# A graph layer: 36 TensorE-gathered tiles in a chunk of five turns and not 35, layer norm in ten gaps and not six

**Profile.** The page is one execution under the profiler, slowest core; times in us unless marked ns, Lnnn a source line. Parts: engine busy times, 40 slices in busy tenths (PEclk is TensorE's granted clock), DMA queues, the critical chain, the costliest instruction groups (busy, mean ns, idle before and its releaser), DMA issues.

```text
span 3501.5 us, 65232 instructions
## 1 busy us (share of the span) xinstructions
PE 3237.4 (92%) x21337; PEld 2585.3 (74%) x21337; DVE 2178.0 (62%) x2864; ACT 346.6 (10%) x526; POOL 2626.3 (75%) x2772
## 2 busy tenths in 40 slices
PE   2699999999999999999999999999999999999996
PEld 1477777777777777777777777777777777777775
DVE  6566666656656656656656656556557566566565
ACT  2001001001001001001001011011011011010001
POOL 7777777777777777777777777777777777777775
PEclk9999999999999999999999999999999999999998
DMA  7322222222222222222222222222222222222221
GB/s 184 65 53 50 54 52 56 51 51 57 51 51 56 52 51 56 51 54 52 53 53 53 52 53 53 51 55 53 51 55 54 49 55 53 52 51 55 51 53 41
DMA packets 291752, 196.28 MB, mean 56 GB/s; under 512 B 131066, under 2 KB 244929, under 8 KB 291464
## 3 DMA queue, kind: packets, MB, share of 16 engines
q0 software_dynamic: 88576, 90.88, 14.0%
q1 hardware_dynamic: 196406, 91.83, 10.4%
q10 hardware_dynamic: 6738, 13.16, 1.3%
HBM read 188.96 MB, written 6.64 MB: 56 GB/s over the span
## 4 chain that ended last, share of the span: by engine, by line
PE 26%; DMA 25%; POOL 24%; issue 13%; DVE 9%; SPq 1%; DVEq 1%; POOLq 0%; ACT 0%; ACTq 0%
POOL rows L249 24%; PE far_x L601 22%; DMA rows<-x_be,index 15%; DMA index<-src_groups 9%; DVE far_hot L588 3%; PE pre L294 2%; DVE msg L311 2%; PE win L323 2%; DVE wide_hot L612 1%; DVEq L344 1%; SPq L641 1%; DMA hT<-x_T 1%; PE far_x L603 0%; SPq L635 0%; DVE wide_hot L516 0%
## 5 line engine op out<-in xcount | busy, mean ns | idle before, releaser
L249 POOL DMA_INDIRECT rows<-x_be,index x2672 | 2529.5, 947 | 814.2 <-issue 748.7
L601 PE MATMUL far_x<-x_parts,far_hot 128*128 128x512 f32 x10920 | 2628.1, 397 | 0.0
L601 PEld LDWEIGHTS far_x<-x_parts,far_hot 128*128 128x128 f32 x10920 | 2020.7, 188 | 450.6 <-issue 4.8
L588 DVE TENSOR_TENSOR far_hot<-far_key,dve_const 128x1664 fp32r<-128x1664 int32 x455 | 855.0, 1879 | 0.0
L612 DVE TENSOR_TENSOR wide_hot<-far_x,far_mask 128x512 f32<-128x512 f32 x455 | 312.9, 688 | 641.4 <-PE far_x L603 635.1
L311 DVE TENSOR_TENSOR msg<-pre,rows 128x512 f32<-128x512 f32 x403 | 277.0, 687 | 562.8 <-DMA rows<-x_be,index 525.8
L330 ACT ACTIVATE msg<-msg 128x512 f32<-128x512 f32 x403 | 254.3, 631 | 2694.2 <-DVE msg L311 2694.2
L294 PE MATMUL pre<-We_diag,edge 64*128 64x128 f32 x3224 | 295.0, 303 | 154.6 <-DVE msg L311 154.5
L294 PEld LDWEIGHTS pre<-We_diag,edge 64*128 64x128 f32 x3224 | 216.8, 191 | 265.7 <-DVE msg L311 157.5
L618 DVE TENSOR_REDUCE rows<-wide_hot 128x64 f32<-128x512 f32 x455 | 312.3, 686 | 27.9
L323 PE MATMUL win<-onehot,msg 128*64 128x64 f32 x6448 | 281.9, 231 | 17.1 <-ACT msg L330 10.6
(11 more groups left out here) (74 smaller groups left out, 305.0 us busy)
## 6 DMA issues: line engine op xcount, KB each, us to landing
edge<-edge_groups SPq DMA_DIRECT2D x403, 128.0 KB
rows<-x_be,index POOLq DMA_INDIRECT x2672
far_key<-far_keys SPq DMA_DIRECT2D x455, 64.0 KB
index<-src_groups SPq DMA_DIRECT2D x403, 4.0 KB
x_class<-x_classes ACTq DMA_DIRECT2D x13, 256.0 KB
hT<-x_T ACTq DMA_DIRECT2D x2, 1568.0 KB, 15.0
xc<-x_chunks ACTq DMA_DIRECT2D x14, 224.0 KB
out<-y ACTq DMA_DIRECT2D x14, 224.0 KB, 2.4
```

The lines of the kernel that those rows point to most:

```text
L249: pool.indirect_dma_start(out=rows[:, s, t * D:(t + 1) * D], out_offset=None, in_=of, in_offset=bass.IndirectOffsetOnAxis(ap=index[:, s, t ...
L588: nc.vector.tensor_tensor(far_hot[:, buffer, :, :], far_key[:].unsqueeze(1).to_broadcast((P, NCLASSES, P)), class_nodes.unsqueeze(2).to_br ...
L601: nc.tensor.matmul(far_x[:, bank, :], far_hot[:, buffer, k, :], x_parts[:, part, k * CX:(k + 1) * CX], start=(k == 0 and part == 0), stop= ...
```

**Old kernel.**

| | us |
|---|---|
| median of 3 runs (3504.12 to 3506.19) | 3506.03 |
| profiled execution, its own time | 3503.32 |
| its span in the trace | 3501.5 |
| TensorE (PE) busy | 3237.4 (92%) |
| GpSimd (POOL) busy | 2626.3 (75%) |
| VectorE (DVE) busy | 2178.0 (62%) |
| ScalarE (ACT) busy | 346.6 (10%) |
| granted TensorE clock, mean | 0.995 of full |

**Computes.**

```python
def _L0_gnn_ref(x, edge_index, edge_attr, We, be, W1, b1, W2, b2, eps_gin, gamma, beta):
    # x: 12500 x 64; 412500 edges sorted by dst; edge_attr: 412500 x 32
    src, dst = (edge_index[0], edge_index[1])
    msg = jax.nn.relu(x[src] + edge_attr @ We + be)
    aggr = jax.ops.segment_sum(msg, dst, num_segments=x.shape[0])
    h = (1.0 + eps_gin) * x + aggr
    h = jax.nn.relu(h @ W1 + b1) @ W2 + b2
    h = jnp.where(h >= 0, h, NEG_SLOPE * h)
    mu = jnp.mean(h, axis=-1, keepdims=True)
    var = jnp.mean((h - mu) ** 2, axis=-1, keepdims=True)
    return (h - mu) / jnp.sqrt(var + LN_EPS) * gamma + beta
...
x = _layernorm(x + _L0_gnn_ref(x, edge_index, edge_attr_32, ...), axis=-1)
```

**Change tried.** The sixth group of each turn keeps its two far tiles; in the fourth turn of each chunk of five (turns 3, 8, ..., 63) the fourth group (q = 3) has two far tiles as well. That is 13 tiles more for TensorE, and 13 gathers fewer. The loops of SyncE, GpSimd, TensorE, ScalarE and VectorE now run over chunks of five written-out turns, and counts are carried in a `Turn`. The set-up has a sixth table of keys. VectorE's layer norm pieces of a chunk stand in ten gaps of two turns (only the reductions and roots are cut apart; the arithmetic is the same), and ScalarE's follow.

```diff
-DOUBLE = 5
-FAR_ITEMS = [(q, TG - 1) for q in range(DOUBLE)] + [(DOUBLE, TG - 2), (DOUBLE, TG - 1)]
-HOT_BUFFER = [0, 1, 0, 1, 0, 1, 2]
+EARLY, LATE = 3, 5
+EARLY_AT = 3
+TURNS_PER_CHUNK = 5
+HOT_BUFFER = {7: [0, 1, 0, 1, 0, 1, 2], 8: [0, 1, 0, 1, 0, 1, 0, 1]}
...
+EARLY_FIRST = EARLY_AT * TURN + EARLY
+EARLY_STEP = TURNS_PER_CHUNK * TURN
+NEARLY = len(range(EARLY_FIRST, NG - 1, EARLY_STEP))
...
-TABLES += [(FAR_FROM + DOUBLE, TURN, NDOUBLE, TG - 2, NFAR)]
+TABLES += [(FAR_FROM + LATE, TURN, NLATE, TG - 2, NFAR), (EARLY_FIRST, EARLY_STEP, NEARLY, TG - 2, NFAR + NLATE)]
...
+        def far_tiles(turn):
+            if turn.first_far is None:
+                return []
+            return [(q, t) for q in range(TURN) for t in range(TG - 1 - (q in turn.doubles), TG)]
+
+        def near_tiles(turn, q):
+            return TG - sum(of == q for of, _ in far_tiles(turn))
+
+        def chunk_turns(first, chunk, turns):
+            got = []
+            for i in range(turns):
+                turn = next_turn(got[-1]) if got else first
+                if i == EARLY_AT:
+                    turn = replace(turn, doubles=(EARLY, LATE), early_row=NFAR + NLATE + chunk)
+                got.append(turn)
+            return got
...
-                    with pool.Fori(FAR_TURN, TURNS) as turn:
+                    for turn in first_chunk[FAR_TURN:]:
                         for q in range(TURN):
-                            pool_group(pool, turn, q, far=True)
+                            pool_group(pool, turn, q)
+                    with pool.Fori(0, NCHUNKS - 2) as c:
+                        for turn in whole_chunk(c):
+                            for q in range(TURN):
+                                pool_group(pool, turn, q)
...
-                def finishing_turn(c, turn):
-                    group(turn, 0)
-                    group(turn, 1)
-                    group(turn, 2)
+                def finishing_turns(c, first, second):
+                    for q in range(3):
+                        group(first, q)
                     dve_leaky(dve, c)
+                    group(first, 3)
                     dve_centre(dve, c, 0)
-                    group(turn, 3)
+                    group(first, 4)
+                    dve_spread(dve, c, 0)
+                    group(first, 5)
                     dve_scaled(dve, c)
-                    group(turn, 4)
+                    group(second, 0)
                     dve_affine(dve, c)
+                    group(second, 1)
                     dve_join(dve, c)
+                    group(second, 2)
                     dve_centre(dve, c, 1)
-                    group(turn, 5)
+                    group(second, 3)
+                    dve_spread(dve, c, 1)
+                    group(second, 4)
                     dve_finish(dve, c)
+                    group(second, 5)
```

More of the change, by code:

```diff
@@ L23 @@
 from contextlib import ExitStack
+from dataclasses import dataclass, replace
 import numpy as np
@@ L70 @@
 PIECE = CX
-DOUBLE = 5
-FAR_ITEMS = [(q, TG - 1) for q in range(DOUBLE)] + [(DOUBLE, TG - 2), (DOUBLE, TG - 1)]
-PER_TURN = len(FAR_ITEMS)
-HOT_BUFFER = [0, 1, 0, 1, 0, 1, 2]
+EARLY, LATE = 3, 5
+EARLY_AT = 3
+TURNS_PER_CHUNK = 5
+HOT_BUFFER = {7: [0, 1, 0, 1, 0, 1, 2], 8: [0, 1, 0, 1, 0, 1, 0, 1]}
 HOT_BUFFERS = 3
-NEAR_TILES = [TG - sum(of == q for of, _ in FAR_ITEMS) for q in range(TURN)]
-NDOUBLE = TURNS - FAR_TURN
+NLATE = TURNS - FAR_TURN
+EARLY_FIRST = EARLY_AT * TURN + EARLY
+EARLY_STEP = TURNS_PER_CHUNK * TURN
+NEARLY = len(range(EARLY_FIRST, NG - 1, EARLY_STEP))
 FULL = NCLASSES - 1
@@ L110 @@
     (SUMMED, SUMMED2), (CENTRED, CENTRED2), (SQUARED, SQUARED2), (INVERTED, INVERTED2))
+@dataclass(frozen=True)
+class Turn:
+    n: object
+    near: tuple
+    first_far: object = None
+    doubles: tuple = ()
+    early_row: object = None
 def build(nc, x, xT, x_chunks, x_classes, src, dst, far_rows, far_cols, edges, consts, We, be, W1, b1, W2, b2,
@@ L258, in filled, with plain @@
         def filled(turn, q):
[L260 to L268, removed]
+            return 2 * turn.n + q // SLOTS + 1
+        def plain(n):
+            return Turn(n, (2 * TG * n,) * SLOTS)
@@ new lines, in far_tiles, with next_turn @@
+        def far_tiles(turn):
[4 more added lines that the diff above has]
+            return TG - sum(of == q for of, _ in far_tiles(turn))
+        def next_turn(turn):
+            near = tuple(turn.near[s] + near_tiles(turn, s) + near_tiles(turn, s + SLOTS) for s in range(SLOTS))
+            n, first_far = turn.n + 1, turn.first_far
+            if first_far is not None:
+                first_far = first_far + len(far_tiles(turn))
+            elif isinstance(n, int) and n == FAR_TURN and turn.doubles is not None:
+                first_far = 0
+            if isinstance(n, int) and n == TURNS:
+                first_far = None
+            return Turn(n, near, first_far, (LATE,))
@@ new lines, in build, with whole_chunk, left_turns @@
+        third_at = next_turn(second_chunk[-1])
+        def whole_chunk(c):
+            near = tuple(a + (b - a) * c for a, b in zip(second_at.near, third_at.near))
+            first_far = second_at.first_far + (third_at.first_far - second_at.first_far) * c
+            first = Turn(TURNS_PER_CHUNK * (c + 1), near, first_far, (LATE,))
+            return chunk_turns(first, c + 1, TURNS_PER_CHUNK)
+        def left_turns():
+            first = next_turn(whole_chunk(NCHUNKS - 3)[-1])
+            return chunk_turns(first, NCHUNKS - 1, LEFT_TURNS)
@@ L270, in at, with tail_turn, gathers @@
+        def tail_turn():
+            return next_turn(left_turns()[-1])
+        def gathers(turn, q):
+            return 16 * (turn.near[q % SLOTS] + sum(near_tiles(turn, p) for p in range(q % SLOTS, q + 1, SLOTS)))
         def at(turn, q, ahead):
             q += ahead
-            return turn + q // TURN, q % TURN
+            return (turn, q) if q < TURN else (next_turn(turn), q - TURN)
         def has_far(turn, q):
-            if not isinstance(turn, int):
-                return True
@@ L278, in has_far, with first_tile @@
-            return FAR_TURN <= turn < TURNS
+            return turn.first_far is not None
         def is_double(turn, q):
-            return q == DOUBLE and has_far(turn, q)
+            return has_far(turn, q) and q in turn.doubles
+        def first_tile(turn, q):
+            return TG - 2 if is_double(turn, q) else TG - 1
         def pe_sums(pe, turn, q, be_in_rows):
             s, u = q % SLOTS, q % PRES
-            pe.wait_ge(rows_added, TURN * turn + q + SLOTS + 1 - PRES)
+            pe.wait_ge(rows_added, TURN * turn.n + q + SLOTS + 1 - PRES)
@@ L301, in by_row_tile, with dve_rows @@
             return ap.rearrange("p (h r x) -> p h r x", h=HALVES, r=ROW_TILES)
-        def dve_rows(dve, turn, q, far, last=False):
-            g, s = TURN * turn + q, q % SLOTS
+        def dve_rows(dve, turn, q, last=False):
+            g, s = TURN * turn.n + q, q % SLOTS
             dve.wait_ge(win_ready, g + 1)
-            dve.wait_ge(gathered[s], gathers(turn, q, far) - (16 * (TG - TAIL_TILES) if last and not far else 0))
-            if far and has_far(turn, q):
+            dve.wait_ge(gathered[s], gathers(turn, q) - (16 * (TG - TAIL_TILES) if last else 0))
+            if has_far(turn, q):
                 dve.wait_ge(far_row_ready, far_index(turn, q, TG - 1) + 2)
@@ L341, in dve_add @@
         def dve_add(dve, turn, q):
-            g = TURN * turn + q
+            g = TURN * turn.n + q
             first = dve.value_load(first_int[0:1, bass.ds(g, 1)], min_val=0, max_val=N - 1)
@@ L422, in dve_spread, with dve_scale @@
                     nc.vector.tensor_reduce(sq_sum[:, norm, :], blocks(sq[:]), AX_X, ALU.add))
+        def dve_scale(dve, c, norm):
             dve.wait_ge(rooted, 2 * c + norm + 1)
@@ L449, in dve_nodes, with hot_buffer @@
             dve_centre(dve, c, 1)
+            dve_spread(dve, c, 1)
             dve_finish(dve, c)
         def far_index(turn, q, t):
-            return PER_TURN * (turn - FAR_TURN) + FAR_ITEMS.index((q, t))
+            return turn.first_far + far_tiles(turn).index((q, t))
+        def hot_buffer(turn, q, t):
+            tiles = far_tiles(turn)
+            return HOT_BUFFER[len(tiles)][tiles.index((q, t))]
         def far_table_row(turn, q, t):
-            return NFAR + (turn - FAR_TURN) if t == TG - 2 else TURN * (turn - FAR_TURN) + q
+            if t == TG - 1:
+                return TURN * (turn.n - FAR_TURN) + q
+            return NFAR + (turn.n - FAR_TURN) if q == LATE else turn.early_row
         def last_rows(b):
@@ L584, in dve_far_hot @@
             i = far_index(turn, q, t)
-            buffer = HOT_BUFFER[FAR_ITEMS.index((q, t))]
+            buffer = hot_buffer(turn, q, t)
             dve.wait_ge(far_loaded, 16 * (i + 1))
@@ L594, in pe_far @@
             i = far_index(turn, q, t)
-            nth = FAR_ITEMS.index((q, t))
```

(154 more changed lines are left out.)

76 lines of the change are left out of this document (44 added, 32 removed).

**Estimate beforehand.** The prediction took GpSimd's gathers, one every 1.25 us, to bound the kernel, with TensorE close behind. Taking off 13 gathers (16.2 us) gave 3506 - 16 = 3490 us, with a range of 3486 to 3501 us.

**Effect.** Run time went down by 0.5%.

The changed kernel takes 3487.96 us (median of 5 runs, 3487.03 to 3488.78), the kernel before 3505.68 us (5 runs); the ratio is 0.995, with the interval 0.9936 to 0.9965. That is 17.7 us less, with 3490 us forecast. The profiled execution took 3487.03 us, with a span of 3485.2 us.

A forecast was written before the change was run, and what follows sets the result against it.

The forecast's parts named there:

- The mechanism of the forecast: In each of 13 chunks one gather comes off GpSimd, the pacing engine: 13 x 1.25 = 16.2 us less.
- GpSimd sets the pace: In the steady part gathers follow each other every 1.25 us; a turn of 41 gathers takes 51.15 us.
- TensorE has room for one more tile in a chunk: The extra tile adds about 5.9 us; TensorE becomes about 250.4 us against GpSimd's 254.6 us, with 4 us left.
- the buffers absorb the turn with eight far tiles: TensorE's 54.3 us against GpSimd's 49.9 us is absorbed by GpSimd's lead; TensorE regains 2.7 us in each other turn.
- GpSimd's lead: GpSimd works up to three groups ahead, about 17 us beyond the group that is summed.
- the lag of 4.4 us: In the eight-tile turn TensorE falls behind GpSimd: 54.3 us of work against 49.9 us.
- the same estimate: Opposing case: unabsorbed eight-tile turns lose 3.2 us in each of 13 chunks, about 3547 us; chance of slower 0.08.
- the spread of the layer norm counts for nothing: Spreading it over ten gaps only takes waits off engines that are not last; no gain was counted.
- the some 0.1 us of the forecast: A few GpSimd gathers beside the layer norm are lengthened by some 0.1 us; nothing was counted for it.

**Why the prediction was right.**

**The main cause.** GpSimd issues its gathers without a break, one each 1.25 us, in both kernels, and the change takes 13 of them off: 13 x 1.25 = 16.2 us of the 17.7 us measured (3505.68 to 3487.96 us). Two kernels show it outright. With 13 gathers left out and nothing put in their place the kernel took 3489.8 us, about the time of the change; with the 13 tiles made by TensorE and the 13 gathers kept it took 3506.5 us, the time of before. The gather count decides, and TensorE's tiles do not. The mechanism of the forecast was right, and not only its number.

**That GpSimd sets the pace was right, though two readings speak against it.** The first is the busy share, 75% for GpSimd and 92% for TensorE before the change. But the busy share leaves out the 0.3 us in which each gather is issued: between 500 and 3400 us GpSimd never stood still for longer than that. A turn of 51.15 us is 41 gathers of 1.25 us. The second is the chain that ended last: after the change it gives TensorE 62% and GpSimd 11%. VectorE then waits longer for far tiles (759.8 us between 500 and 3400 us, 557.3 us before) and less for gathered rows (190.0 us, 457.6 us before), and the chain, followed back through VectorE, comes to TensorE more often; that this is the reason is argued. What is shown is that the share does not name the pace: with TensorE's 13 tiles taken away again, and the gathers still left out, it fell to 28%, and the time stayed; with tiles and gathers both kept it was 53% at the time of before.

**That TensorE has room for one more tile in a chunk was right, with little left.** For TensorE's work in a chunk 250.4 of 254.6 us were forecast; a stretch of 256 us, about a chunk, shows 250.32 us. In the turn behind one with eight far tiles TensorE is busy without a pause, 51.20 of 51.20 us.

**That the buffers absorb the turn with eight far tiles was right, and was the weakest step, because it was argued and not counted.** By the forecast's estimate TensorE needs 54.3 us for such a turn, in which GpSimd takes 49.95 us, and GpSimd's lead was put at about 17 us. Counted in the trace of the kernel before, the time from the end of the sum that frees a slot to the gather that writes it is 14.3 us at the median and only 8.9 us at least. So the step stood on about half of the lead that it reckoned with, which was still more than the lag of 4.4 us that it forecast. The least lead fell to 5.7 us, and no gather waited. Had each such turn lasted TensorE's 54.3 us, the kernel would have taken 3547 us by the same estimate.

**That the spread of the layer norm counts for nothing was right as far as can be measured.** With the layer norm spread and the tiles left as before the kernel took 3504.6 us, a ratio of 0.9997 (0.9988 to 1.0007). With the 13 tiles and the layer norm in its old gaps it took 3492.3 us, some 2 us over the kernel that has 13 gathers left out and the spread layer norm, 3489.8 us on the same chip. That difference lies inside the intervals and was not settled. A gather takes longer beside some operations of the layer norm, by up to 0.4 us and not the some 0.1 us of the forecast. But what these gathers add up to does not follow the spread: in the profiled executions it is 7.7 us in the kernel before, and with the spread layer norm 8.8 us with the tiles as before and 6.8 us in the changed kernel.

**The 1.5 us between 16.2 and 17.7 us** are not accounted for in full, and need not be: the interval of the ratio leaves anything from 12 to 22 us, and the two profiled executions differ by 16.3 us, not 17.7 us. In their traces the gathers' stretch is 16.9 us shorter, 0.7 us more than the 13 gathers; the gathers lengthened over 0.96 us, from 140 us on, exceed 0.944 us by 7.7 us in all before and by 6.8 us after, which is 0.9 us. The rest is of the size by which runs of one kernel differ. That the forecast came within about 2 us of the median is in part luck; that 13 gathers are worth some 16 us is not.

**What to carry to other kernels.**

An engine that waits for nothing is found by the longest gap in front of its instructions and by a period that is its count times its distance, not by its busy share and not by its share of the chain; here each instruction taken off it was worth about its distance, and it will be as long as no other engine becomes the pace. Here work could be moved to an engine that was 92% busy before and 95% after, because its sum over the repeating pattern stayed below the pacing engine's and the buffers covered the worst turn: count the least lead that the buffers leave, before and after. To tell which of two nearly full engines sets the pace, take the work off one without giving it to the other, and give it to the other without taking it off the first.

**What the runs showed of the hardware.**

**Gathers beside VectorE's work on the node tile.** In the kernel with the layer norm in its old gaps and 36 tiles in a chunk, GpSimd's timeline and VectorE's, near 608 us:

```profile
607.11 0.94 POOL L260 DMA_INDIRECT rows<-x_be,index  x1 [0.30 <-issue]
608.36 1.34 POOL L260 DMA_INDIRECT rows<-x_be,index  x1 [0.31 <-issue]
610.00 0.94 POOL L260 DMA_INDIRECT rows<-x_be,index  x1 [0.30 <-issue]
```

```profile
608.26 0.63 DVE L490 TENSOR_TENSOR y<-y,rstd 128x448 f32<-128x448 f32 x1
608.80 0.68 DVE L398 TENSOR_TENSOR onehot<-dve_const,rel 128x512 f32<-128x512 f32 x1
```

The gather that begins beside the scaling of `y` takes 1.34 us and not 0.94 us; it ends 0.81 us after the scaling. It is the same in the kernel before:

```profile
1633.69 0.63 DVE L425 TENSOR_TENSOR y<-y,rstd 128x448 f32<-128x448 f32 x1
...
1633.83 1.31 POOL L249 DMA_INDIRECT rows<-x_be,index  x1 [0.31 <-issue]
```

Counted through the traces of the kernels before and after, from 140 us on, each gather of over 0.97 us (44 and 29) begins while VectorE runs an operation of the layer norm that takes two inputs from SBUF, the large on-chip memory (`y` with `rstd`, `row_sum`, `xc`, `gamma_sb` or `beta_sb`), and ends 0.81 to 0.83 us after that operation. Of the 1657 and 1727 gathers that begin during another VectorE instruction, which takes at most one input from SBUF (the other, as `pre` or `far_x`, lies in PSUM, the memory of TensorE's sums), none takes over 0.97 us. So the sum of the lengthenings hangs on how many gathers happen to begin beside such an operation: 7.7 us before, 6.8 us after the change, 10.1 us with the tiles and the old gaps, 8.8 us with the spread layer norm and the tiles as before, 7.1 us with the gathers left out, 9.2 us with tiles and gathers both kept.

**Longer loops load their instructions again.** The loop bodies of five written-out turns moved 3.21 MB and 1.38 MB of instructions on two queues; before it was 0.29 MB and 0.11 MB. VectorE stands still once in a chunk at the first instruction of its loop, behind the jump back; in the changed kernel this ends at 809.83 us:

```profile
807.63 0.22 DVE L411 TENSOR_TENSOR hT<-win,hT 128x64 f32 x1
809.83 0.69 DVE L398 TENSOR_TENSOR onehot<-dve_const,rel 128x512 f32<-128x512 f32 x1 [1.98 <-issue]
```

Such idle time before the one-hot comes to 19.9 us in 11 times between 500 and 3400 us, 1.6 to 2.1 us each, and there was none before. The Trainium skill, "Runtime: NRT & Kernel Launch", section "Instruction fetch mechanics", says that a jump to code outside the window at hand waits for a fetch; the 2 us agree with that. GpSimd's loop was written out alike and shows no gap over 0.3 us. The longer loops cost nothing that can be measured here, and VectorE is not the pace: the kernel with the long loops and the old tiles took 3504.6 us against 3505.9 us.
